# Attention, router and experts on one core: queue order of the softmax planes and of x's rest part, and a second set of banks for routed tiles

## What was changed

In SyncE's and GpSimd's loops the transfer and the join of tile t + 8's planes come first. In VectorE's loop the rest part of x for tiles 25 to 31 moves ahead of the two pieces and of `normal`. Routed tiles alternate between two sets of three banks, and the up projection waits for the products of two tiles before instead of one.

```diff
@@ -399,6 +399,10 @@
                 at = (b, j + 2) if b == 0 else (b, j) if b < NB - 1 else (b - 1, ITEMS - 1) if j < 2 else (b, 0)
                 dispatched[at] += (JT * b + j,)
 
+        def up_banks(t):
+
+            return (m.pc, m.pd)[t % 2], m.pa[:, t % 2]
+
         def last_bank(t):
             return (m.pa, m.pc, m.pb, m.pd)[t % 4]
 
@@ -498,10 +502,10 @@
                 eng.dma_start(m.att_t[:], m.atp[:].rearrange("p two n -> p (two n)"), transpose=True).then_inc(s.d_att, 16)
 
             for t in range(NT):
+                if BYPE <= t + AHEAD < NT:
+                    turn_att(t + AHEAD)
                 if t + 2 < NT:
                     load_xt(t + 2)
-                if BYPE <= t + AHEAD < NT:
-                    turn_att(t + AHEAD)
                 if t == 24:
                     eng.wait_ge(s.g_attj, NT - BYPE)
                 if t >= 24:
@@ -711,10 +715,10 @@
 
             rstd_rows(0)
             for t in range(NT):
+                if BYPE <= t + AHEAD < NT:
+                    join_att(t + AHEAD)
                 if t >= 1:
                     rstd_sums(t - 1)
-                if BYPE <= t + AHEAD < NT:
-                    join_att(t + AHEAD)
                 if t + 1 < NT:
                     rstd_rows(t + 1)
             rstd_sums(NT - 1)
@@ -1038,7 +1042,8 @@
 
             def routed_silu(t):
                 eng.wait_ge(s.p_ru, t + 1)
-                gates = (m.pc[:, 1, 0:REST], m.pc[:, 0])
+                pair, _ = up_banks(t)
+                gates = (pair[:, 1, 0:REST], pair[:, 0])
                 for i, cols in enumerate(PARTS):
                     if t >= 1:
                         eng.wait_ge(s.v_rh, 2 * (t - 1) + i + 1)
@@ -1219,13 +1224,15 @@
                     sum_stats(t - 1)
                 if u + 1 < NT:
                     inverse(u + 1)
+                if t >= 24 and t + 1 < NT:
+                    x_low(t + 1)
                 if t >= 24:
                     early_low(3 * (t - 24))
                 if t >= 1:
                     normal(t - 1)
                 if t >= 24:
                     early_low(3 * (t - 24) + 1)
-                if 2 <= t + 1 < NT:
+                if 2 <= t + 1 <= 24:
                     x_low(t + 1)
                 if u < NT:
                     att_low(u)
@@ -1442,7 +1449,8 @@
             def routed_product(t):
                 if t >= HR:
                     eng.wait_ge(s.d_ht[t % HR], nth(t - HR, HR))
-                ups = (m.pc[:, 1, REST:2 * REST], m.pa[:, 0])
+                pair, one = up_banks(t)
+                ups = (pair[:, 1, REST:2 * REST], one)
                 for i, cols in enumerate(PARTS):
                     eng.wait_ge(s.a_sil, 2 * t + i + 1)
                     eng.tensor_tensor(m.rh[t % HR][:, cols], m.sil[:, cols], ups[i], ALU.mult).then_inc(s.v_rh, 1)
@@ -1694,11 +1702,12 @@
             def routed_up(t, place, up_loaded):
                 eng.wait_ge(s.g_w, up_loaded)
                 eng.wait_ge(s.d_g[t % GR], nth(t, GR))
-                if t >= 1:
-                    eng.wait_ge(s.v_rh, 2 * t)
+                if t >= 2:
+                    eng.wait_ge(s.v_rh, 2 * (t - 1))
+                pair, one = up_banks(t)
                 for c in range(DC):
-                    for to, first, cols in ((m.pc[:, 0], 0, 512), (m.pc[:, 1, 0:2 * REST], 512, 2 * REST),
-                                            (m.pa[:, 0], HID + REST, 512)):
+                    for to, first, cols in ((pair[:, 0], 0, 512), (pair[:, 1, 0:2 * REST], 512, 2 * REST),
+                                            (one, HID + REST, 512)):
                         ins = eng.matmul(to, m.gt[t % GR][:, c, :], m.we[:, bass.ds(place + (c * 2 * HID + first), cols)],
                                          start=c == 0, stop=c == DC - 1)
                 ins.then_inc(s.p_ru, 1)
```

## What the kernel has to compute

```python
def _L0_xattn_ref(teacher_logits, teacher_features, Wq, bq, Wk, bk):
    query = jnp.einsum('bnc,dc->bnd', teacher_features, Wq) + bq
    key = jnp.einsum('bnc,dc->bnd', teacher_features, Wk) + bk
    energy = jnp.einsum('bnd,bmd->bnm', query, key)
    attention = jax.nn.softmax(energy, axis=-1)
    return jnp.einsum('bln,bmn->blm', teacher_logits, attention)

def _L0_ffn_ref(x, gate_w, w1, w2, w3, sw1, sw2, sw3, expert_bias):   # 8 experts, top 2, hidden 704
    scores = jax.nn.sigmoid(xt @ gate_w.T)
    _, sel = jax.lax.top_k(scores + expert_bias[None, :], TOP_K)
    ...
    routed_in = xt[tok_idx] * scores_sorted[:, None]
    routed_out = _grouped_swiglu(routed_in, w1, w2, w3, num_tokens_per_expert)   # in bf16
    shared = jax.nn.silu(xt @ sw1.T) * (xt @ sw3.T) @ sw2.T
    return shared.at[tok_idx].add(routed_out)

x = x + _L0_xattn_ref(_layernorm(x), ctx_1024, Wq, bq, Wk, bk)
x = x + _L0_ffn_ref(_layernorm(x), gate_w, w1, w2, w3, sw1, sw2, sw3, expert_bias)
```

## The kernel as it stood

| | before |
|---|---|
| median of 3 runs | 1789.0 us (1788.79 to 1790.7) |
| the profiled execution's own time | 1786.88 us |
| its span | 1785.3 us |
| TensorE matmuls busy | 1746.6 us (98%) |
| VectorE, ScalarE, GpSimd busy | 790.3, 694.2, 274.2 us |
| chain that ended last, share of TensorE | 77% |
| attention sums, from the chain | about 84 to 487 us |
| shared up projection | about 491 to 1006 us |
| routed tiles | about 1006 to 1534 us |
| last stage | 1534 to 1781 us |

### Its profile

The page is one execution under the profiler, slowest core; times in us unless marked ns, Lnnn a source line. Parts: engine busy times, 40 slices in busy tenths (PEclk is TensorE's granted clock), DMA queues, the critical chain, the costliest instruction groups (busy, mean ns, idle before and its releaser), DMA issues.

```text
span 1785.3 us, 24436 instructions
## 1 busy us (share of the span) xinstructions
PE 1746.6 (98%) x7957; PEld 1243.1 (70%) x7957; DVE 790.3 (44%) x1290; ACT 694.2 (39%) x884; POOL 274.2 (15%) x366
## 2 busy tenths in 40 slices
PE   8889999999999999999999999999999999999998
PEld 6678788877778778778778644444444444688887
DVE  5667788886733223222224122222322232465655
ACT  5666777767465355455352011112211122111010
POOL 0022333331101111111012000000000000222221
PEclk9989999999999999999999999999999999999999
DMA  6459888788655345335335899994799996687775
GB/s 242 158 149 265 237 224 221 214 236 230 214 147 165 100 137 136 106 118 141 107 118 179 174 181 190 202 179 101 149 193 175 183 186 119 214 269 245 258 249 185
DMA packets 337556, 325.78 MB, mean 182 GB/s; under 512 B 257824, under 2 KB 267168, under 8 KB 336544
## 3 DMA queue, kind: packets, MB, share of 16 engines
q1 hardware_dynamic: 307472, 231.14, 50.6%
q0 software_dynamic: 19744, 74.46, 18.6%
q10 hardware_dynamic: 10224, 18.62, 3.1%
HBM read 190.91 MB, written 107.48 MB: 167 GB/s over the span
## 4 chain that ended last, share of the span: by engine, by line
PE 77%; DVE 7%; ACT 5%; issue 5%; DMA 3%; POOL 1%; SPq 0%; ACTq 0%; DVEq 0%; POOLq 0%
PE ps_a L1631 15%; PE ps_b L1631 12%; PE ps_c L1702 12%; PE ps_b L1714 10%; PE ps_a L1702 7%; PE ps_a L1745 3%; PE ps_d L1745 3%; PE ps_b L1745 3%; PE ps_c L1745 3%; DMA att_t<-atp 2%; PE ps_a L1569 2%; DVE keep_nmax L1108 2%; PE ps_b L1569 2%; DVE keep_bs L1134 1%; ACT att L867 1%
## 5 line engine op out<-in xcount | busy, mean ns | idle before, releaser
L1702 PE MATMUL ps_c<-we,rt_gt 128*128 x1136 | 307.8, 353 | 3.9 <-DVE rt_rh L1448 3.9
L1631 PE MATMUL ps_a<-xt,wu 128*128 128x512 f32 x1152 | 266.1, 390 | 0.0
L1631 PEld LDWEIGHTS ps_a<-xt,wu 128*128 128x128 f32 x1152 | 215.6, 188 | 44.7
L1631 PE MATMUL ps_b<-xt,wu 128*128 128x512 f32 x960 | 222.4, 390 | 0.0
L1702 PE MATMUL ps_a<-we,rt_gt 128*128 x568 | 215.3, 379 | 0.0
L1631 PEld LDWEIGHTS ps_b<-xt,wu 128*128 128x128 f32 x960 | 179.6, 188 | 37.7
L1714 PE MATMUL ps_b<-we,rt_ht 128*128 x852 | 195.5, 379 | 2.0 <-DVE rl_y L1454 2.0
L1702 PEld LDWEIGHTS ps_c<-we,rt_gt 128*128 128x128 bf16 x1136 | 111.1, 98 | 111.9 <-issue 5.0
L1045 ACT ACTIVATE rl_sil<-ps_c 128x192 f32<-128x192 f32 (+1 forms) x142 | 58.1, 461 | 285.8 <-PE ps_a L1702 285.8
L1448 DVE TENSOR_TENSOR rt_rh<-rl_sil,ps_c 128x192 bf16<-128x192 f32 x71 | 25.2, 354 | 292.1 <-ACT rl_sil L1045 292.1
L1569 PE MATMUL ps_a<-att,rows_xh 128*128 128x512 f32 x512 | 142.1, 398 | 11.1 <-DVE rows_xl L1126 5.9
(11 more groups left out here) (228 smaller groups left out, 2540.4 us busy)
## 6 DMA issues: line engine op xcount, KB each, us to landing
we<-in_w POOLq DMA_DIRECT2D x32, 704.0 KB, 7.5
y_d<-rl_y ACTq DMA_DIRECT2D x71, 256.0 KB, 4.1
rows_xraw<-in_xt SPq DMA_DIRECT2D x32, 512.0 KB, 5.2
rows_xr<-in_x SPq DMA_DIRECT2D x32, 512.0 KB, 3.5
x_d<-rows_xr SPq DMA_DIRECT2D x32, 512.0 KB, 4.1
x2p_d<-rows_x2p SPq DMA_DIRECT2D x32, 512.0 KB, 3.3
hid_xo<-x_d SPq DMA_DIRECT2D x32, 512.0 KB, 3.8
late_xd<-x_d SPq DMA_DIRECT2D x32, 512.0 KB, 4.8
```

The lines of the kernel that those rows point to most:

```text
L1631: ins = eng.matmul(bank[:, i], m.wu[k][:, hw, c, :], xb[:, hx, c, :], start=first and c == 0, stop=last and c == DC - 1)
L1702: ins = eng.matmul(to, m.gt[t % GR][:, c, :], m.we[:, bass.ds(place + (c * 2 * HID + first), cols)], start=c == 0, stop=c == DC - 1)
```

## Measured

The kernel now needs 0.89% more time.

The changed kernel took 1803.97 us (median of 4 runs, 1803.34 to 1805.49) against 1788.89 us for the kernel before: a ratio of 1.0089, 95% interval 1.0073 to 1.0105. The change makes the kernel about 16 us slower.

| stretch of the span | before | after | difference |
|---|---|---|---|
| start of tile 24's sums | 394.75 us | 418.88 us | +24.1 us |
| from there to the shared up projection | to 490.68: 95.93 us | to 510.69: 91.81 us | -4.1 us |
| from there to the last stage | to 1534.13: 1043.45 us | to 1550.58: 1039.87 us | -3.6 us |
| from there to the end | to 1785.3: 251.2 us | to 1801.7: 251.1 us | 0 |

The account below looks back on a forecast made before the run. The prediction took TensorE to bound the kernel, so the change was worth what it removed from TensorE's waits. It summed 3.9 + 4 + 0.5 = 8.4 us off 1789.0, giving 1780.6 us, range 1774 to 1787 us.

Parts of the forecast that it names:

- Routed tiles: In the routed stage, two bank sets remove two TensorE waits for the previous tile's products: 3.9 us gained.
- End of the attention stage: Before and at tile 28, x's rest part ahead of two next-stage pieces saves TensorE 4 of about 5 us.
- Softmax planes: In the attention stage, earlier transfer and join gain 0.5 us; their 11.4 us loop fits the 12.3 us tile, closely.
- The transfer ahead of the load: At the batch borders, where waits for joined planes are 5.3 us in three, an earlier transfer saves perhaps 1 us.
- The way to the other side: In the attention stage, transfers at 8.5 us make the loop 13.1 us, 17 us lost, near 1798 us; slower: 0.06.

## Review

### Why the prediction was wrong

The main cause: the change made GpSimd's join of the softmax planes (a copy of 2.5 us) start earlier, and it then ran while VectorE came to its shift, a 128 x 1 operation of 0.15 us. The shift was held until the copy ended, 2.23 us. It stands ahead of the maximum, the exponent and the planes in a loop of VectorE and ScalarE that was already as long as TensorE's tile, so the tile went from 12.3 to 14.39 us. Fifteen tiles were hit: 15 x 2.08 us = 31 us of holds. The other tiles up to there became about 7 us shorter (from tile 5's shift to tile 6's 12.93 instead of 15.84 us, from tile 23's to tile 24's 9.24 instead of 11.73 us), so 24 us show at the start of tile 24's sums. With the shift alone moved back in VectorE's loop, behind the maximum, the statistics and the inverse of the row sum, and all of the change kept, the kernel took 1776.06 us instead of 1803.97 us, with the kernel before at 1787.14 and 1788.89 us in the two series.

The prediction gave 1780.6 us and 84% for faster; the kernel got 0.9% slower. Point by point:

- Routed tiles: a second set of banks was to save 3.9 us of waits for the products of the tile before. Right. The wait vanished, and the stretch from the shared up projection to the last stage became 3.6 us shorter.
- End of the attention stage: x's rest part ahead of the pieces was to save 4 us. Right. The stretch from tile 24 to the shared up projection became 4.1 us shorter in the changed kernel. With the orders of transfer and join put back, leaving only these two parts, it became 3.6 us shorter, and the kernel took 1779.91 us against 1787.14 us.
- Softmax planes: transfer and join at the head of their queues were to gain 0.5 us. This step failed. It lost 24 us. The step summed the loop of transfer, join, statistic, normalisation and x load (11.4 us against a tile of 12.3 us) and called the join's new place harmless because it fitted. It treated the join as a wait between queues only, and did not ask what VectorE would be doing during those 2.5 us. The trace of before already had the warning: the normalisation took a median of 2.99 us, and 0.81 us when no copy ran beside it. In most tiles that price fell into slack; moved to the head of the loop it became the tile's length. The step also passed over how little slack there was: in the trace of before the chain runs through VectorE and ScalarE at 12.30 us per tile, which is the same as TensorE's 12.3 us (start us, us, what):

```profile
222.32 1.29 DVE keep_bs L1134 x2
234.62 1.29 DVE keep_bs L1134 x2
```

- The transfer ahead of the load, part of that step: it gained more than the 1 us given to it. With the transfer ahead and the join put back the kernel took 1774.56 us, 5.3 us less than with both put back. The chain of before shows what stood ahead of the transfer near tile 16: the held normalisation, and behind it x's rest part and the load of x that waits for it (start us, us, what):

```profile
290.08 3.00 DVE rows_x L1165
295.07 7.97 DMA att_t<-atp
303.09 3.64 POOL att_r L710
```

Three times (at 203.42, 290.08 and 376.74 us) that chain runs so from a held normalisation into the transfer, so there the hold did not fall into slack; in the kernel with the transfer ahead and the join put back it never does. That this is the whole of the 5.3 us is not shown.

- The way to the other side, in which the loop of transfer, join and load outgrows the tile and the kernel ends near 1798 us, had the right sign but another mechanism: it needed planes that land late, after 8.5 us. That its time lies near the measured 1803.97 us is luck. In the changed kernel they landed earlier than before (median 4.7 against 6.8 us), and that, with the join's new place, brought the copy to the shift. The loop it described is real: with the transfer put back and the join left ahead, planes land after a median of 6.9 us, GpSimd stands for them with the row statistic behind, the tile takes 12.96 us and the kernel 1794.14 us, with only one shift held.

That a copy on GpSimd can hold VectorE is in the Trainium skill, "SBUF — State Buffer", section "Who interferes with whom": a VectorE instruction with two SBUF inputs, or one in a two-port mode, which a `tensor_scalar` can enter, and a GpSimd instruction that reads SBUF exclude each other, the later one blocks whole, and the order of issue decides which one that is. The traces agree: the shift has two SBUF inputs and took 2.23 instead of 0.15 us, and the normalisation is a `tensor_scalar` and took 2.99 instead of 0.81 us, each begun 0.1 to 0.2 us after the copy, while the maximum, which reads PSUM, and the statistics, with one SBUF input, kept 1.22 and 1.28 us beside a running copy. Which mode the normalisation was in, no run here shows.

### What to carry to other kernels

Before an operation of GpSimd is moved, look up in the timeline which VectorE operation it will meet at the new place, and what stands behind that one; a hold that costs nothing in one place can set the period in another, and a column of 0.15 us is held as long as a row of a thousand elements. When two loops of different engines are equally long (here 12.3 us each), "it fits" has to be shown for both. When an operation has been moved early and now holds another one, moving the one that is held is a way out beside undoing the move: the first brought some 27 us back here, the second about as much (1776.06 and 1774.56 us).

### What was not expected of the hardware

- A 128 x 1 operation of VectorE took 2.23 us instead of 0.15 us beside a GpSimd copy, the whole of what was left of the copy. The hold also goes the other way: the join's own copy took up to 3.63 us in the kernel before, against a median of 2.54 us, when it began within 0.02 us of VectorE's subtraction for x's rest part, which kept its 1.22 us.
- A load of 512 KB issued 0.4 us ahead on the same queue went with a transposing transfer that was about 1.4 us longer: with the join in its old place it landed after a median of 6.9 us behind the load and 5.5 us ahead of it. Whether it is the queue or the shared bandwidth was not separated.
